# Two large depthwise convolutions with group norms: the low operand in two pieces, a 15-step norm chain, and the residual add moved in long slots

## The diff under test

The operand of a job is cut into an inner and an outer piece. Each has its own high part, low part and semaphores; TensorE begins a job on the inner piece and waits for the outer one only before the outer products. In long slots GpSimd takes the differences of the inner piece first, and copies 256 elements per partition so that the piece is contiguous.

The norm chain has 15 counted steps in place of 22: the raw `bn_stats` records of the four bands are copied side by side, and a single `bn_aggr` over them replaces two `bn_aggr` and the combining of seven partial means and variances. All up to the variance now stands in the chain's first part, so that ScalarE's square root can start there.

In long slots the order after `transpose_out` is now inner low part, residual add, the chain's rest (slots 2 and 8), outer low part; before, the chain stood ahead of `combine`, and the residual followed the low part. `p2` and the gathered records lie in the buffer `yt`, so ScalarE's copy of `p2` waits for the residual add of the job before, in place of its `outputs`.

```diff
-NORM_STEPS = 22
+NORM_STEPS = 15
...
-        p2 = sb("p2", [P, JH * B])
         yt = sb("yt", [P, N])
+        p2 = yt[:, 0:JH * B]
+        gathered = yt[0:B, JH * B:JH * B + HALVES * CG * 6]
...
# GpSimd, long slots
-                    nc.gpsimd.tensor_tensor(differences_held(), shifted_even(), repeated_odd(), ALU.subtract)
-                    nc.gpsimd.tensor_tensor(*differences_of_halves(), ALU.subtract).then_inc(xd_ready, 1)
+                    nc.gpsimd.tensor_tensor(*differences_of_halves(), ALU.subtract)
+                    nc.gpsimd.tensor_copy(*members()).then_inc(xd_inner_ready, 1)
+                    nc.gpsimd.tensor_tensor(differences_held(), shifted_even(), repeated_odd(), ALU.subtract
+                                            ).then_inc(xd_ready, 1)
...
# ScalarE
             def high(i, s):
-                act.wait_ge(xd_ready, n + 1)
+                if PATTERN[s][0] == FIRST:
+                    act.wait_ge(xd_inner_ready, first_ordinal(i, s) + 1)
+                else:
+                    act.wait_ge(xt_ready, n + 1)
...
+                source, high_part = inner_operand(i, s, x_hi)
+                nc.scalar.activation(high_part, source, ACT.Copy).then_inc(hi_inner_ready, 1)
+                act.wait_ge(xd_ready, n + 1)
+                source, high_part = outer_operand(i, s, x_hi)
                 nc.scalar.activation(high_part, source, ACT.Copy).then_inc(hi_ready, 1)
             def copy_p2(i, s):
...
-                    act.wait_ge(y_ready, n)
+                    act.wait_ge(residual_added, n)
...
# VectorE, normalisation_begins
-                link(nc.vector.bn_aggr(agg[:, 0, :], parts[:, 0].rearrange("p c k -> p (c k)")))
-                link(nc.vector.bn_aggr(agg[0:B * (BANDS - 1), 1, :], ...))
-                settle()
+                if positive(added):
+                    dve.wait_ge(residual_added, added)
                 for q in range(BANDS):
                     held = min(2, HALVES - 2 * q)
-                    link(nc.vector.tensor_copy(halves[:, :, 2 * q:2 * q + held].rearrange("b s k -> b k s"),
-                                               agg[B * q:B * q + B, 0:held, :]))
+                    link(nc.vector.tensor_copy(gathered[:, q * 2 * CG * 6:(q * 2 + held) * CG * 6],
+                                               parts[B * q:B * q + B, 0:held].rearrange("p k c n -> p (k c n)")))
+                dve.wait_ge(norm_chain, f * NORM_STEPS + done[0])
+                nc.vector.memset(small[:, 1:2], 0.0)
+                link(nc.vector.bn_aggr(small[:, 2:4], gathered))
+                dve.wait_ge(norm_chain, f * NORM_STEPS + done[0])
+                nc.vector.tensor_scalar(small[:, 4:5], small[:, 3:4], EPS, None, ALU.add).then_inc(var_ready, 1)
# VectorE, normalisation_ends: the seven operations from halves to var_ready are gone
...
# VectorE: low is now low_inner (increments lo_inner_ready) and low (the outer piece, lo_ready)
...
# VectorE, a long slot
-                        if early1:
-                            normalisation_ends(i * 2 + 1, norm1, job(i, LAST_FIRST) + 1)
...
                         combine(i, s)
...
                         outputs(i, s)
                         transpose_out(i, s)
                         if after and not low_first:
+                            low_inner(*after)
+                        if not low_first:
+                            add_residual(i, s)
+                        if early2:
+                            normalisation_ends(norm2_ordinal(group2), norm2, normalised)
+                        if early1:
+                            normalisation_ends(i * 2 + 1, norm1, job(i, LAST_FIRST) + 1)
+                        if after and not low_first:
                             low(*after)
-                        add_residual(i, s)
+                        if low_first:
+                            add_residual(i, s)
# VectorE, a short slot: low_inner and low, both after the residual as before
...
# TensorE
-                    if k == before_outer and positive(n + 1 - P_RING):
-                        pe.wait_ge(image_ready, n + 1 - P_RING)
+                    if k == before_outer:
+                        pe.wait_ge(lo_ready, n + 1)
+                        if positive(n + 1 - P_RING):
+                            pe.wait_ge(image_ready, n + 1 - P_RING)
...
-                    pe.wait_ge(lo_ready, n + 1)
+                    pe.wait_ge(lo_inner_ready, n + 1)
```

More of the change, by code:

```diff
@@ L66 @@
 AT_D2 = AT_D + 2 * JE
-AT_ODD = AT_D2 + 2 * JZ + 1
+AT_MEMBERS = AT_D2 + 2 * JZ
+AT_ODD = AT_MEMBERS + JZ + 1
 N_T = AT_ODD + JE + 1
@@ L290, in conv_norm_kernel @@
         norm2 = sb("norm2", [P, 2])
-        agg = sb("agg", [P, 2, 2])
-        halves = sb("halves", [B, 2, HALVES])
-        halves_tmp = sb("halves_tmp", [B, 2, HALVES])
         small = sb("small", [B, 8])
@@ L334, in conv_norm_kernel @@
         xt_ready = sem("xt_ready")
+        xd_inner_ready = sem("xd_inner_ready")
         xd_ready = sem("xd_ready")
+        hi_inner_ready = sem("hi_inner_ready")
         hi_ready = sem("hi_ready")
+        lo_inner_ready = sem("lo_inner_ready")
         lo_ready = sem("lo_ready")
@@ L468, in differences_of_halves, with members, inner_operand, outer_operand @@
                     xt_view(AT_ODD - 1, [[2 * B, 2], members, evens]), xt_view(AT_ODD, [[0, 2], members, evens]))
[L470 to L477, removed]
+        def members():
+            return xt[:, AT_MEMBERS * B:(AT_MEMBERS + JZ) * B], xt_view(AT_ODD, [[2 * B, JZ], [1, B]])
+        def inner_operand(i, s, tile):
+            if PATTERN[s][0] == FIRST:
+                start, size, at = AT_D2, N_HALVED * B, place(i, s) + 2 * N_D
+            else:
+                start, size, at = AT_EVEN + 1, N_D, place(i, s)
+            return xt[:, start * B:start * B + size], tile[:, at:at + size]
+        def outer_operand(i, s, tile):
+            at = place(i, s) + (0 if PATTERN[s][0] == FIRST else N_D)
+            return xt[:, AT_D * B:AT_D * B + 2 * N_D], tile[:, at:at + 2 * N_D]
         def sums_view(i, s):
@@ L483, in p2_common @@
         def p2_common():
-            return bass.AP(p2, B, [[JH * B, P], [0, 2], [2 * B, JQ], [1, B]])
+            return bass.AP(yt, B, [[N, P], [0, 2], [2 * B, JQ], [1, B]])
         def p2_odd():
-            return bass.AP(p2, B, [[JH * B, P], [2 * B, JQ], [1, B]])
+            return bass.AP(yt, B, [[N, P], [2 * B, JQ], [1, B]])
         def p2_by_parity():
-            return bass.AP(p2, 0, [[JH * B, P], [B, 2], [2 * B, JQ], [1, B]])
+            return bass.AP(yt, 0, [[N, P], [B, 2], [2 * B, JQ], [1, B]])
         def outer(i, s):
@@ L787, in copy_p2 @@
                 else:
-                    nc.scalar.activation(p2[:], acc[:, ring(i, s, P_RING), 0, 0:JH * B], ACT.Copy).then_inc(p2_copied, 1)
+                    nc.scalar.activation(p2, acc[:, ring(i, s, P_RING), 0, 0:JH * B], ACT.Copy).then_inc(p2_copied, 1)
             def root(f):
@@ L909, in link, with normalisation_begins @@
                 ins.then_inc(norm_chain, 1)
-            def normalisation_begins(f, g, parts, parts_ready):
+            def normalisation_begins(f, g, parts, parts_ready, added):
                 done[0] = 0
@@ L919, in normalisation_begins @@
                 nc.vector.memset(small[:, 1:2], 0.0)
-                link(nc.vector.bn_aggr(agg[:, 0, :], parts[:, 0].rearrange("p c k -> p (c k)")))
-                link(nc.vector.bn_aggr(agg[0:B * (BANDS - 1), 1, :],
-                                       parts[0:B * (BANDS - 1), 1].rearrange("p c k -> p (c k)")))
-                settle()
+                if positive(added):
+                    dve.wait_ge(residual_added, added)
                 for q in range(BANDS):
                     held = min(2, HALVES - 2 * q)
-                    link(nc.vector.tensor_copy(halves[:, :, 2 * q:2 * q + held].rearrange("b s k -> b k s"),
-                                               agg[B * q:B * q + B, 0:held, :]))
+                    link(nc.vector.tensor_copy(gathered[:, q * 2 * CG * 6:(q * 2 + held) * CG * 6],
[5 more added lines that the diff above has]
+                nc.vector.tensor_scalar(small[:, 4:5], small[:, 3:4], EPS, None, ALU.add).then_inc(var_ready, 1)
             def normalisation_ends(f, norm, normalised=None):
@@ L932, in settle @@
                     dve.wait_ge(norm_chain, f * NORM_STEPS + done[0])
[L934 to L947, removed]
                 dve.wait_ge(std_ready, f + 1)
@@ L959, in normalisation_ends @@
                 settle()
-                link(nc.vector.scalar_tensor_tensor(small[:, 6:7], small[:, 6:7], -1.0, small[:, 7:8], ALU.mult, ALU.mult))
+                link(nc.vector.scalar_tensor_tensor(small[:, 6:7], small[:, 2:3], -1.0, small[:, 7:8], ALU.mult, ALU.mult))
                 settle()
@@ L967, in normalisation_ends, with normalisation @@
                 assert done[0] == NORM_STEPS
-            def normalisation(f, g, parts, parts_ready, norm, normalised=None):
```

(38 more changed lines are left out.)

## The program it belongs to

```python
def _gn(v, G=32, eps=1e-05):
    ...
    m = jnp.mean(g, axis=(2, 3, 4), keepdims=True)
    s = jnp.var(g, axis=(2, 3, 4), keepdims=True)
    return ((g - m) / jnp.sqrt(s + eps)).reshape(v.shape)

x = x + _L0_conv_ref(_gn(x), L0_conv_weight, L0_conv_bias_term)   # 31 x 31 depthwise
x = x + _L1_conv_ref(_gn(x), ...)                                 # 11 x 11 depthwise
```

## Where the time went without the edit

| | before |
|---|---|
| median time | 3796.46 us (3794.69 to 3796.62) |
| the profiled execution: time / span | 3793.75 us / 3792.0 us |
| TensorE (PE) matmul busy | 3529.6 us, 93% |
| VectorE (DVE) busy | 3284.3 us, 87% |
| ScalarE (ACT) busy | 1203.3 us, 32% |
| GpSimd (POOL) busy | 1130.2 us, 30% |
| DMA queue of the loads and stores, share of 16 engines | 80.2% |
| mean granted TensorE clock | 0.969 of full speed |

### One profiled run, no edit

The page is one execution under the profiler, slowest core; times in us unless marked ns, Lnnn a source line. Parts: engine busy times, 40 slices in busy tenths (PEclk is TensorE's granted clock), DMA queues, the critical chain, the costliest instruction groups (busy, mean ns, idle before and its releaser), DMA issues.

```text
span 3792.0 us, 65954 instructions
## 1 busy us (share of the span) xinstructions
PE 3529.6 (93%) x21312; PEld 3349.7 (88%) x21312; DVE 3284.3 (87%) x4851; ACT 1203.3 (32%) x1442; POOL 1130.2 (30%) x660
## 2 busy tenths in 40 slices
PE   5889999999999999999999999999999999999997
PEld 5889898898898898988988988989889889899896
DVE  7888898888988888988889888889888898888887
ACT  3333333333333333333333333333333333333332
POOL 6113332223332233332223323333223323233332
PEclk9999999999999999999999999999999999999999
DMA  9987887879877878878788778888787887788673
GB/s 183 199 174 152 156 159 148 155 156 170 155 145 148 167 153 156 161 147 155 158 165 156 145 147 165 156 156 158 149 156 157 163 158 145 147 166 168 121 141 82
DMA packets 896128, 587.51 MB, mean 155 GB/s; under 512 B 501656, under 2 KB 858136, under 8 KB 895576
## 3 DMA queue, kind: packets, MB, share of 16 engines
q1 hardware_dynamic: 895416, 585.62, 80.2%
q10 hardware_dynamic: 544, 0.38, 0.1%
HBM read 499.20 MB, written 86.61 MB: 154 GB/s over the span
## 4 chain that ended last, share of the span: by engine, by line
PE 51%; DVE 28%; issue 15%; SPq 2%; POOL 1%; DMA 1%; DVEq 1%; ACT 0%; POOLq 0%; ACTq 0%
PE acc L1226 51%; DVE acc L1023 5%; DVE yt L1032 5%; DVE x_lo L1006 4%; DVE halves_tmp L939 3%; SPq L535 2%; DVE halves_tmp L941 2%; DVE part L976 1%; DVE raw L1041 1%; DVE p L1013 1%; DVE norm L965 1%; DMA toep<-padded 1%; DVE halves L926 1%; DVE x_lo L1004 0%; DVE agg L921 0%
## 5 line engine op out<-in xcount | busy, mean ns | idle before, releaser
L1226 PE MATMUL acc<-x_hi,toep 128*112 128x224 f32 (+5 forms) x14208 | 3406.6, 330 | 255.3 <-DVE x_lo L1006 178.0
L1226 PEld LDWEIGHTS acc<-x_hi,toep 128*112 128x112 f32 x14208 | 2454.5, 188 | 383.9 <-issue 182.3
L1226 PE MATMUL acc<-x_lo,toep 128*112 128x224 f32 (+5 forms) x7104 | 2343.7, 330 | 0.0
L1226 PEld LDWEIGHTS acc<-x_lo,toep 128*112 128x112 f32 x7104 | 1333.5, 188 | 51.0
L739 POOL TENSOR_TENSOR xt<-xt 128x960 f32<-128x960 f32 x188 | 423.6, 2253 | 1535.1 <-DVE xt L985 1535.1
L776 ACT ACTIVATE x_hi<-xt 128x256 fp32r<-128x256 f32 (+1 forms) x384 | 347.5, 905 | 1212.7 <-POOL xt L739 1193.9
L1023 DVE TENSOR_TENSOR acc<-acc,p 128x896 f32<-128x896 f32 x384 | 418.6, 1090 | 342.2 <-PE acc L1226 340.1
L736 POOL TENSOR_TENSOR xt<-xt 128x960 f32<-128x960 f32 x180 | 406.9, 2261 | 1016.8 <-DVE xt L985 1016.8
L774 ACT ACTIVATE x_hi<-xt 128x1472 fp32r<-128x1472 f32 x192 | 275.5, 1435 | 770.4 <-POOL xt L737 682.1
L985 DVE STREAM_TRANSPOSE xt<-images 128x960 f32<-128x960 f32 x384 | 451.1, 1175 | 14.0 <-ACT images L763 1.3
L1041 DVE TENSOR_TENSOR raw<-yt,raw 128x896 f32 (+1 forms) x384 | 422.4, 1100 | 30.3 <-DVE yt L1032 12.9
(11 more groups left out here) (62 smaller groups left out, 456.2 us busy)
## 6 DMA issues: line engine op xcount, KB each, us to landing
toep<-padded SPq DMA_DIRECT2D x384, 322.0 KB
toep<-padded SPq DMA_DIRECT2D x384, 273.0 KB
toep<-padded SPq DMA_DIRECT2D x384, 217.0 KB
out_dram<-raw SPq DMA_DIRECT2D x189, 336.0 KB, 5.6
raw<-in_x_dram SPq DMA_DIRECT2D x93, 672.0 KB, 11.7
toep<-padded SPq DMA_DIRECT2D x768, 58.5 KB
toep<-padded SPq DMA_DIRECT2D x384, 80.5 KB
toep<-padded SPq DMA_DIRECT2D x384, 47.2 KB
```

The costliest lines, as they stand in the source:

```text
L1226: last = nc.tensor.matmul(dst, toeplitz(toep, f, place_of_toep, part, w), src[:, cols], start=(m == matrices[0][0] and part == 0 and src i ...
```

## On the chip

Faster: a run takes 7.2% less time than it did.

The changed kernel takes 3523.35 us (median, 3521.38 to 3524.11) against 3795.9 us (median of four runs of the kernel before): ratio 0.9281, 95% interval 0.9265 to 0.9298. It is 7.2% faster, 272.5 us; the forecast was 3625 us, between 3605 and 3670.

The account below looks back on a forecast made before the run. The prediction took TensorE to bound the kernel: 3796 us minus 178 us of waits for the low operand, with some 7 us left over for late outer pieces, gives 3625 us, 8 times in 10 between 3605 and 3670.

Parts of the forecast that it names:

- the bound: Whole kernel: TensorE bounds it, its matmuls busy for 3529.6 of 3792.0 us; VectorE shouldn't become the new bound.
- the sum: Whole kernel: 3796 minus TensorE's 178 us of waits for the low operand, some 7 us left over, gives 3625 us.
- some 7 us left over: Outer pieces in long slots: about 7 us of TensorE waits for late ones stay in the forecast time.
- the 3.5 us it gave: VectorE's norm chain: dropping operations of 1.97 and 1.12 us and some short ones saves 3.5 us net per chain.
- the 5 to 6 us forecast: Slots with a norm chain: combine comes 5 to 6 us earlier, with chain shortened and its end moved behind the outputs.
- not 7: Slots with a norm chain: inner low part ready about 7 us earlier than the whole low part, beyond the 6.8 us longest wait.
- some 200: VectorE over the whole kernel: its own load falls by some 200 us.
- The rival: Outer products in 192 long slots: TensorE waits about 1 us each, returning 192 us, 3811 us; chance of slower 0.03.

## Afterwards

### Why the prediction was right and wrong

The direction and the bound were right, the gain was forecast too small: 3625 us was forecast, 3523 measured, against 3796 before.

**The main cause.** The change takes away every wait of TensorE for the low operand in the steady loop, about two in a turn: 61 waits and 178.0 us before, 2 waits and 6.6 us after. Nearly all of them had cost twice: their own 2.9 us, and then some 3 us of matmuls at a granted clock of 0.50, on average about 1.6 us more. Idle time fell by 172.0 us and matmul busy time by 98.3, together the 270.3 us of the span.

**The step that failed** was the sum, "3796 minus 178, with some 7 us left over". It took a wait at its own length and left out the term of the clock, 98.3 us. The mean clock of 0.969 with TensorE busy at 93% showed before the change that there was something to win, and the granted clock behind one wait gives its size. The Trainium skill, page TensorE: Matmul & The Clock Gate, section "HAM oscillation — how this bites in real kernels", tells of a loop whose every wait for a DMA, about 3 to 5 us long there, is followed by matmuls at the lower clock. The trace here agrees, with 7 to 8 matmuls in a microsecond at 0.50 behind a wait of 2.76 us, and 12 at 1.00. But not every wait had this price: between 400 and 3300 us the clock fell behind 49 of the 51 waits of the kernel before (2.8 to 3.0 us each), behind 43 of 51 (1.9 us) with all changed but TensorE waiting for both pieces, behind 27 of 51 (1.9 to 2.2 us) with the two-piece operand alone, and behind 19 of 51 (1.6 to 1.8 us) with all changed but the place of the chain's rest. Why it fell behind some and not behind others of the same length stays open.

The sum's "some 7 us left over" agrees only by luck with the 6.6 us of waits that stay: it was meant for late outer pieces, and no wait of that kind is left, while 6.4 of the 6.6 us are one wait for an inner piece in the last slots.

**Right in size, wrong in reason: the chain.** The prediction took two operations of 1.97 and 1.12 us for work that the shorter chain removes. VectorE's time for the chain did fall by about the 3.5 us it gave (8.8 us up to combine, now 3.5 and 1.85 behind the residual), but those operations were waits for GpSimd. Combine came 5.3 us earlier, within the 5 to 6 us forecast; the inner low part ended 5.1 us earlier than the whole one had, and not 7, since VectorE now waits 1.34 us for TensorE at its outputs. VectorE's whole load fell by 137.9 us, not by some 200. With the chain shortened alone, in its old place, two other multiplications of one column took 1.95 and 0.97 us beside GpSimd's differences, and the kernel took 3740 us. With the rest moved to where GpSimd is idle, the two slow operations of the old 22 steps took 0.22 and 0.16 us there. With everything changed but the rest put back ahead of combine it was 3670 us, and the long operations were back. The Trainium skill, page SBUF — State Buffer, section "Who interferes with whom", has a rule for it: VectorE and GpSimd share a pair of ports, and a VectorE instruction with two SBUF inputs, or in a two-port mode, is blocked for the whole of a GpSimd instruction that reads SBUF and began first. The traces agree: 2.11 and 1.03 us beside GpSimd's 2.27 and 1.29, and 0.15 us with GpSimd idle.

**No part alone was enough.** The prediction named moved chain, shorter chain and early inner piece side by side and did not ask what each is worth without the others. The runs:

| kernel | median us | TensorE's waits for the low operand: us, times | matmul busy us |
|---|---|---|---|
| before | 3796 | 178.0, 61 | 3529.6 |
| 15-step chain alone | 3740 | 146.3, 61 | 3511.0 |
| chain's rest moved alone | 3735 | 143.0, 61 | 3508.6 |
| two-piece operand alone | 3706 | 125.5, 61 | 3495.0 |
| 15 steps and rest moved, one piece | 3687 | 104.7, 118 | 3490.9 |
| all, but the rest ahead of combine | 3670 | 106.6, 61 | 3477.9 |
| all, but TensorE waits for both pieces (a single run) | 3771 | 127.9, 90 | 3550.5 |
| all | 3523 | 6.6, 2 | 3431.3 |

Alone the three win 55, 60 and 90 us, 206 together, and the whole wins 272. The reason is that the low operand has two limits in a row. One is VectorE, which comes late from the chain. The other is the operand's own way from transpose over GpSimd and ScalarE, 5.5 us when it goes in one piece; with the chain's rest moved alone VectorE stood waiting for the high part up to 2.4 us, and TensorE's waits fell only from 178.0 to 143.0 us. Pieces let the inner part arrive early, the moved rest lets VectorE take it up. Without either of them, the rest as changed, over 100 us of waits stay (104.7 and 106.6); with both no wait is left behind which the clock could fall.

**The rival** of the prediction, 1 us lost before the outer products in each of 192 long slots because the residual stands ahead of the outer piece (3810 us by its terms, not 3811), did not come about: no wait for an outer piece is on record. The danger was real, though. When TensorE had to have both pieces before it began, the kernel took 3771 us.

Not measured: the two-piece operand and the moved rest with the 22 steps kept, so that it is open whether the shorter chain is needed beside those two (with the operand in one piece and the rest moved it was worth 48 us, 3735 against 3687); the residual's new place by itself; GpSimd's differences at another time with the chain left where it was; and the changed kernel with its chain made longer by work that nothing uses.

### What to carry to other kernels

A wait of TensorE of a few microseconds is to be priced with the half-clock stretch behind it, here 1.6 us on top of 2.9; the granted clock in windows behind some waits gives the figure. It is to be taken from several waits: behind those of 1.6 to 2.2 us the clock fell at 19 to 43 of 51, depending on the kernel. A tiny VectorE operation that takes microseconds is to be held against GpSimd's timeline before one shortens the chain around it: moving it may be worth more than removing it. Where a wait has two limits in a row, taking away one gives back little, and the gain of the last step is larger than that of any step alone.

### What the runs showed of the hardware

An aggregate of 252 columns took 1.28 us, four times the 0.31 us of one of 36, so that one large aggregate is dearer than the two small ones (0.31 and 0.25 us) that it replaced. A short wait of TensorE hardly shows as idle time: at one start of a job in the kernel that waits for both pieces, the last matmul of a job and the first of the next just last longer together (0.78 in place of 0.45 us). The granted clock stayed at 1.00 behind it, and likewise behind a wait of 0.84 us with 15 steps, the rest moved and the operand in one piece, while behind one of 1.87 us it fell to 0.50.
